# A top-32 attention stage of a four-image transformer: the query tiles of each image from the last to the first

## The chip, the cores and the metric

The kernel runs on one core of a Trainium2 chip. The metric is device microseconds (us) of one execution. A core has a matmul engine (TensorE, PE in the rows; PEld is its weight load), a vector engine (VectorE, DVE), an activation engine (ScalarE, ACT), a general engine (GpSimd, POOL) and an engine that issues transfers (SyncE, SP). Each engine runs its own list of instructions in order; semaphores tie them together.

## The reference, cut to what matters

The input is four images of 512 tokens with a class token in front, 256 features. Two layers follow the first token attention: a causal attention with a mixture of experts, then a causal attention that keeps only the 32 largest scores of each query, with a second mixture of experts. The change lies in the second layer's attention and in the gate of its experts:

```
scores = jnp.einsum('bhqd,bhkd->bhqk', q, k) / math.sqrt(D_HEAD)      # 16 heads of 16
scores = jnp.where(causal, neg_inf, scores)
vals, idx = jax.lax.top_k(scores, K_S)                                # K_S = 32
masked = jnp.put_along_axis(jnp.full_like(scores, -jnp.inf), idx, vals, axis=-1, inplace=False)
attn = jax.nn.softmax(masked, axis=-1)
out = jnp.einsum('bhqk,bhkd->bhqd', attn, v)
y = out @ Wo.T + bo
h = h + y
gate_logits = selu(layernorm(h) @ gate_wi + gate_bi) @ gate_wo + gate_bo
topv, topi = jax.lax.top_k(gate_logits, 2)
```

## The kernel before, in words

The program runs its stages one after the other with a barrier between them. The stage in question is `attend_top` (from line 776). Everything ahead of it and behind it (dispatch to the last experts, the gather and the store of the output) stays as it is.

**Tiles, units, rounds.** The 2048 token queries are 16 tiles of 128, four per image. Tile J of an image (J = 0 to 3) covers the image's queries 128 J to 128 J + 127. A tile is 16 units: four head groups g by four strips of 32 queries. A unit holds 4 heads by 32 queries on 128 partitions, and its rows are as wide as the causal mask lets them be: 33, 65, 97, 129 keys for the strips of J = 0, up to 417, 449, 481, 513 for J = 3 (`place` line 897, `keys` line 902). So J = 0 is the narrow tile and J = 3 the wide one. Units are worked in pairs; a pair is a round (128 rounds, 8 per tile). With the class tokens there are 17 steps T: T = 0 the class tokens, T = 1 to 16 the tiles in the order of the work.

**One round.** PE makes the scores (`scores`, line 1044), two rounds ahead. DVE takes the eight largest (`largest`, L1383), POOL negates the maximum (`negate`, L1312), ACT makes the exponentials (`expo`, L1193 and L1195), DVE removes the 32 largest in four takes of eight (L1391 and L1401) with three searches between them (L1396), POOL subtracts what is left (`subtract`, L1327), PE transposes (`turn`, L1078), ACT copies out (`turned`, L1205). Every second round PE multiplies with the values (`values`, L1092), ACT copies the result (`values_out`, L1213) and PE turns it back (`turn_back`, L1102).

**Follow-up.** When a tile's contexts are whole, each tile goes through two chains of small steps on PE, ACT, POOL and DVE. NORMED: denominators, scale, turn_context, context_out, project_out, sum_copy, residual (POOL, L999 and L1001), moments (DVE, L1414), normalise, turn_normed, normed_out. ROUTED: hidden_0, hidden_out_0, hidden_1, join_0, hidden_out_1, join_1, route, logits_out, add_bias, search (PE L1143 and L1152, ACT L1259 to L1266, POOL L1016, L1019 and L1027, DVE L1421 and L1423). All matmuls of the follow-up share one bank of PSUM, `ps_x`, which a step gets only when the step before it in the bank has been copied out (`bank_free`, line 965).

**Where a step stands.** A planner (lines 922 to 963) runs when the program is built. It gives each round a width in time, `0.8 + 0.0083 * keys` per unit, splits it in two halves, and puts each step into the first half at which its forerunner should be done. After the last round it goes on with halves of 10 us. In a round k, `follow(k, 0)` stands after the searches for the maxima of the next round on DVE and after `negate` on POOL, ahead of the exponentials on ACT and ahead of the transposes on PE; `follow(k, 1)` stands at the round's end. Steps of one half stand on POOL in the order join_0, join_1, add_bias, scale, residual, normalise.

**Loads.** SP loads queries, keys and values per image and head group (lines 1031 to 1040). The load for the next image waits until the last tile of the image before has made its scores (queries, keys) or its value products (values) of that group.

Of the kernel before, what the change touches and what calls it, by code (L numbers as in the profile page):

```python
# [775 lines left out]
def attend_top(c, tag, w_out, gate, idx, weight):  # L776
# [24 lines left out]
    with c.stage() as st:  # L801
# [95 lines left out]
        def place(U):  # L897

            n, v = U // PER_TILE, U % PER_TILE
            return n // NQ, n % NQ, v // 4, n % NQ * 4 + v % 4  # L900

        def keys(U):
            return 1 + QS * (place(U)[3] + 1)
# [72 lines left out]
            return step_of.get((name, 2 * k + half))  # L976

        def tile(T):
            return T - 1 if T else NT

        def rows(T):
            return P if T else B
# [6 lines left out]
        def scale(eng, T):  # L989
            n = tile(T)  # L990
            eng.wait_ge(rden_ok, T)
            eng.tensor_tensor(c.ctx[:, n, :].rearrange("p (h d) -> p h d", d=HD), raw_ctx[:, n % 2, :, 0:HD],
                              rden[:, n % 2, :].rearrange("p (h a) -> p h a", a=1).broadcast_to([P, NH, HD]),
                              ALU.mult).then_inc(scale_ok, 1)

        def add_residual(eng, T):
# [46 lines left out]
        def _(pe):  # L1043
            def scores(U):
# [1 line left out]
                q, k = qs[g], ks[g]  # L1046
                own = keys(U) - QS
                base = bank(U)
                if j == 0:
                    pe.wait_ge(loaded[g], 16 * NLOADS * (b + 1))  # L1050
                if before[U] is not None:
                    pe.wait_ge(e_ok, before[U] + 1)
# [29 lines left out]
            def values(m):  # L1082
                b, J, g, _ = place(4 * m)
                v = vs[g]
                if J == 0:
                    pe.wait_ge(v_loaded[g], 16 * 2 * (b + 1))
                pe.wait_ge(t_out, 4 * m + 4)
                pe.wait_ge(tail_ok, m + 1)
                for ch in range(J + 1):
                    for h in range(HG):  # L1090
                        lanes = slice(QS * h, QS * h + QS)
                        pe.matmul(ps_pv[lanes, :], v[:, ch, lanes], prob_t[:, m % 2, ch, h, :],  # L1092
                                  start=ch == 0, stop=False)
                for h in range(HG):
                    lanes = slice(QS * h, QS * h + QS)
                    mm = pe.matmul(ps_pv[lanes, P - QS:P], v[0:1, J + 1, lanes], tail_t[:, m % 2, lanes],
                                   start=False, stop=True)
                mm.then_inc(pv_mm, 1)
# [281 lines left out]
        def _(dve):  # L1380
# [21 lines left out]
                ins.then_inc(left_ok if step == 6 else pick, 1)  # L1402

            def denominators(T):
                n = tile(T)
                dve.wait_ge(back_ok, G * T)
                if T >= 3:
                    dve.wait_ge(scale_ok, T - 2)
                dve.reciprocal(rden[:, n % 2, :], raw_ctx[:, n % 2, :, HD]).then_inc(rden_ok, 1)

            def moments(T):
                r, n = rows(T), tile(T)
# [1452 lines left out]
```

## Time and profile before

| | us |
|---|---|
| median of three runs | 2110.85 (2108.46 to 2111.05) |
| the profiled execution | 2116.56 |
| its span in the trace | 2114.8 |
| first tile's first removal (DVE) | at 1187.66 |
| end of the last round (DVE) | at 2030.66 |
| from there to the end of the last search of the stage | 42.0 |

Times inside the trace are us from the span's start. A row of the timeline has start, duration, engine, line, operation, output and inputs, shape, and in square brackets how long the engine sat idle just before and which instruction it waited for. The granted clock (PEclk) is the share of full speed at which TensorE ran.

### The profile page before, as it was taken

To read this page: it belongs to the slowest core of one execution; us is meant where nothing else is said; L and a number is where in the kernel's file an instruction comes from. 1 tells how busy PE (TensorE), PEld (TensorE's weight loads), DVE (VectorE), ACT (ScalarE), POOL (GpSimd) and SP (SyncE) were. 2 spreads that over 40 slices of the span, in tenths; PEclk is the share of its full clock that TensorE was granted. 3 is DMA by queue.
4 is the path that set the end of the run, shared out by engine and by line. 5 is a ranking of instruction groups with operands and counts; after the bars stand their busy time and mean duration, and the time that the engine had idled before them with its cause. 6 is when DMAs were issued, how large, how long until landed. Compare 5 with 4: busy or idle time off the path is not lost. (4 is left out here: it accounts for less than half of the span.)

```text
span 2114.8 us, 35166 instructions
## 1 busy us (share of the span) xinstructions
PE 1455.6 (69%) x10396; PEld 857.9 (41%) x10397; DVE 1481.7 (70%) x4798; ACT 829.2 (39%) x2059; POOL 571.3 (27%) x1028
## 2 busy tenths in 40 slices
PE   6488897958888622999957266666666665666651
PEld 3122234524444421666623144444454444444440
DVE  3578885647777630111157599989998999899945
ACT  2166665214555400222224244345444444444430
POOL 4100000320000014000053145454554554455520
PEclk9699999978999955999979556666776677667765
DMA  5572220352331501111145400110011001100001
GB/s 162 172 260 77 70 80 9 95 153 80 75 76 40 246 23 68 45 45 45 45 152 161 123 2 8 49 26 1 9 48 27 1 12 46 25 2 1 1 1 41
DMA packets 87485, 137.61 MB, mean 65 GB/s; under 512 B 9720, under 2 KB 68000, under 8 KB 85540
## 3 DMA queue, kind: packets, MB, share of 16 engines
q1 hardware_dynamic: 84068, 127.38, 20.5%
q0 software_dynamic: 3264, 8.41, 1.2%
q8 instruction: 69, 1.13, 0.2%
q14 instruction: 84, 0.69, 0.1%
HBM read 82.50 MB, written 53.76 MB: 64 GB/s over the span
## 5 line engine op out<-in xcount | busy, mean ns | idle before, releaser
L1401 DVE MATCH_REPLACE8 top_left<-top_next,top_left 128x65 f32<-128x65 f32 (+15 forms) x768 | 322.1, 427 | 0.0
L1396 DVE MAX8 top_next<-top_left 128x8 f32<-128x65 f32 (+15 forms) x768 | 300.6, 432 | 0.0
L1327 POOL TENSOR_TENSOR top_e<-top_e,top_left 128x129 f32<-128x129 f32 (+15 forms) x256 | 190.9, 767 | 209.2 <-DVE top_left L1401 209.0
L1193 ACT ACTIVATE top_e<-top_ps_s,top_neg_max 128x129 f32<-128x129 f32 (+15 forms) x256 | 125.1, 489 | 286.8 <-POOL top_neg_max L1312 277.2
L667 DVE TENSOR_REDUCE tok_rowmax<-tok_ps_s 128x1 f32<-128x512 f32 x256 | 167.1, 688 | 44.6 <-PE tok_ps_s L509 42.0
L1078 PE MATMUL top_ps_pt<-ident,top_e 128*128 128x128 f32 x640 | 144.0, 352 | 73.7 <-issue 47.6
L1954 DVE TENSOR_TENSOR moe_hid<-moe_act_gate,moe_ps_h 128x512 f32<-128x512 f32 x39 | 26.8, 688 | 220.3 <-ACT moe_act_gate L1915 220.3
L667 DVE TENSOR_REDUCE rot_rowmax<-rot_ps_s 128x1 f32<-128x128 f32 (+3 forms) x256 | 115.6, 487 | 47.1 <-PE rot_ps_s L512 43.2
L640 ACT ACTIVATE tok_et<-tok_ps_st 128x1024 f32<-128x1024 f32 x128 | 124.5, 1021 | 54.3 <-PE tok_ps_st L543 54.1
L1854 PE MATMUL moe_ps_h<-moe_w,moe_rows_t 128*128 x312 | 142.5, 600 | 0.4 <-issue 0.4
L1078 PEld LDWEIGHTS top_ps_pt<-ident,top_e 128*128 128x128 f32 x640 | 100.3, 181 | 96.0 <-issue 91.0
L509 PE MATMUL tok_ps_s<-tok_ks,tok_qs 96*128 96x512 bf16 x256 | 103.2, 415 | 39.3 <-DMA tok_ks<-k_parts 29.5
L1061 PE MATMUL top_ps_s<-top_ks,top_qs 96*32 96x1 bf16 (+7 forms) x1024 | 80.0, 331 | 69.4 <-DMA top_ks<-k_parts 40.7
L1143 PE MATMUL top_ps_x<-gate_x_t,gate_wi 128*128 128x128 f32 (+1 forms) x528 | 109.8, 389 | 21.4 <-ACT gate_high L1263 11.7
L1759 POOL DMA_INDIRECT moe_xs<-ctx,row x34 | 33.4, 982 | 328.8 <-issue 328.8
L640 ACT ACTIVATE rot_et<-rot_ps_st 128x1024 f32<-128x1024 f32 (+3 forms) x128 | 88.0, 703 | 82.9 <-PE rot_ps_st L546 82.8
L1383 DVE MAX8 top_raw<-top_ps_s 128x8 f32<-128x129 f32 (+15 forms) x256 | 100.5, 432 | 25.8 <-PE top_ps_s L1063 25.7
L1092 PE MATMUL top_ps_pv<-top_prob_t,top_vs 128*32 128x128 f32 x1280 | 69.8, 366 | 70.8 <-ACT top_prob_t L1205 70.8
L1143 PEld LDWEIGHTS top_ps_x<-gate_x_t,gate_wi 128*128 128x128 f32 x528 | 102.9, 299 | 28.4 <-issue 16.0
L1205 ACT ACTIVATE top_prob_t<-top_ps_pt 128x128 f32<-128x128 f32 (+3 forms) x256 | 103.4, 432 | 27.5 <-PE top_ps_pt L1078 27.1
L1391 DVE MATCH_REPLACE8 top_left<-top_e 128x129 f32<-128x129 f32 (+15 forms) x256 | 107.5, 427 | 0.3 <-issue 0.3
L1312 POOL TENSOR_SCALAR top_neg_max<-top_raw 128x1 f32<-128x1 f32 x256 | 53.5, 213 | 167.3 <-DVE top_raw L1383 164.2
(343 smaller groups left out, 3170.1 us busy)
## 6 DMA issues: line engine op xcount, KB each, us to landing
moe_w<-in_moe_w SPq DMA_DIRECT2D x3, 4096.0 KB, 24.2
moe_xs<-zeros SPq DMA_DIRECT2D x1, 5120.0 KB, 20.9
last_xs<-zeros SPq DMA_DIRECT2D x1, 5120.0 KB, 33.8
moe_rows<-moe_xs SPq DMA_DIRECT2D x40, 128.0 KB
moe_ys<-moe_y SPq DMA_DIRECT2D x38, 128.0 KB, 1.7
v_rows<-tok_va SPq DMA_DIRECT2D x4, 1024.0 KB, 5.1
tok_vs<-v_rows SPq DMA_DIRECT2D x16, 256.0 KB
v_rows<-rot_va SPq DMA_DIRECT2D x4, 1024.0 KB, 5.0
```

The costliest lines, as they stand in the source:

```text
L509: mm = pe.matmul(ps_s[:, u % 2, 0:keys(qt)], lhs, k[0:PARTS * HD, h, k0:k0 + keys(qt)], start=True, stop=not causal)
L640: act.activation(et[:, kt % 2, 2 * pr:2 * pr + 2, q_from(kt):], ps_st[:, 2 * pr:2 * pr + 2, q_from(kt):], ACT.Exp).then_inc(exp_ok, 1)
L667: dve.tensor_reduce(rowmax[:, g % 2, u:u + 1], ps_s[:, u % 2, 0:keys(qt)], AX_X, ALU.max).then_inc(max_ok, 1)
L1078: mm = pe.transpose(ps_t[:, U % 2, ch * P:ch * P + P], e[:, U % KEPT, ch * P:ch * P + P], c.ident[:, :])
L1143: mm = pe.matmul(out[:, i * P:i * P + r], gate_wi[:, ch, f * P:f * P + P], x_t[:, ch, 0:r], start=ch == 0, stop=ch == DC - 1)
L1193: act.activation(e[:, U % KEPT, 0:keys(U)], row(U), ACT.Exp, bias=neg_max[:, U % 4:U % 4 + 1]).then_inc(e_ok, 1)
L1205: act.activation(prob_t[:, m % 2, 0:J + 1, :, QS * (U % 4):QS * (U % 4) + QS], ps_t[:, U % 2, 0:P * (J + 1)].rearrange("p (c h q) -> p c h ...
L1327: pool.tensor_tensor(e[:, U % KEPT, 0:w], e[:, U % KEPT, 0:w], left[:, U % 4, 0:w], ALU.subtract).then_inc(prob_ok, 1)
L1391: dve.match_replace(left[:, U % 4, 0:w], e8[:, U % 4, :], e[:, U % KEPT, 0:w], 0.0).then_inc(pick, 1)
L1396: dve.max(next8[:, U % 2, step // 2, :], left[:, U % 4, 0:keys(U)]).then_inc(pick, 1)
L1401: ins = dve.match_replace(left[:, U % 4, 0:w], next8[:, U % 2, step // 2 - 1, :], left[:, U % 4, 0:w], 0.0)
L1854: mm = pe.matmul(ps_h[:, k % 2, half, :], rows_t[:, k % 2, ch, :], w1[:, ch, bass.ds(e, 1), half * S:half * S + S].rearrange("p a n -> p ( ...
```

## The change

Tile order within an image is turned round: the tiles of an image are worked as J = 3, 2, 1, 0. `place` maps a round to its tile by the turned order, `tile` maps a step T to the row of the tile in `h` and `ctx`, the waits for a new image's loads stand at the new first tile, and the two buffers of contexts and denominators are counted by the order of the work. The planner's rules and costs are the same; since its widths follow the rounds, it places the steps anew.

```diff
         def place(U):
 
             n, v = U // PER_TILE, U % PER_TILE
-            return n // NQ, n % NQ, v // 4, n % NQ * 4 + v % 4
+            J = NQ - 1 - n % NQ
+            return n // NQ, J, v // 4, J * 4 + v % 4
...
         def tile(T):
-            return T - 1 if T else NT
+
+            return (T - 1) // NQ * NQ + NQ - 1 - (T - 1) % NQ if T else NT
...
         def scale(eng, T):
             n = tile(T)
             eng.wait_ge(rden_ok, T)
-            eng.tensor_tensor(c.ctx[:, n, :].rearrange("p (h d) -> p h d", d=HD), raw_ctx[:, n % 2, :, 0:HD],
-                              rden[:, n % 2, :].rearrange("p (h a) -> p h a", a=1).broadcast_to([P, NH, HD]),
+            eng.tensor_tensor(c.ctx[:, n, :].rearrange("p (h d) -> p h d", d=HD), raw_ctx[:, (T - 1) % 2, :, 0:HD],
+                              rden[:, (T - 1) % 2, :].rearrange("p (h a) -> p h a", a=1).broadcast_to([P, NH, HD]),
...
-                if j == 0:
+                if J == NQ - 1 and j % 4 == 0:
                     pe.wait_ge(loaded[g], 16 * NLOADS * (b + 1))
...
-                if J == 0:
+                if J == NQ - 1:
                     pe.wait_ge(v_loaded[g], 16 * 2 * (b + 1))
...
-                dve.reciprocal(rden[:, n % 2, :], raw_ctx[:, n % 2, :, HD]).then_inc(rden_ok, 1)
+                dve.reciprocal(rden[:, (T - 1) % 2, :], raw_ctx[:, (T - 1) % 2, :, HD]).then_inc(rden_ok, 1)
```

In the changed program the lines behind `tile` have numbers higher by two. Three places show what the planner makes of the new order.

**The end of the stage on PE.** The rows begin with the value products of the last quad of units (L1092 before, L1094 now). L1152/L1154 is route, L1102/L1104 turn_back, L1109/L1111 turn_context, L1120/L1122 project_out, L1128/L1130 turn_normed, L1143/L1145 hidden. Before:

```order
L1092 MATMUL top_ps_pv<-top_prob_t,top_vs 32x128 x16
L1096 MATMUL top_ps_pv<-top_tail_t,top_vs 32x32 x4
L1152 MATMUL top_ps_x<-gate_wo,gate_hid 128x256 x8
L1102 MATMUL top_ps_pv<-ident,top_pv_rows 128x128
L1109 MATMUL top_ps_x<-ident,ctx 128x128 x2
L1120 MATMUL top_ps_x<-top_wo,top_ctx_t 128x256 x2
L1128 MATMUL top_ps_x<-ident,ctx 128x128 x2
L1143 MATMUL top_ps_x<-gate_x_t,gate_wi 128x128 x8
L1143 MATMUL top_ps_s<-gate_x_t,gate_wi 128x128 x8
L1152 MATMUL top_ps_x<-gate_wo,gate_hid 128x256 x8
```

Now:

```order
L1094 MATMUL top_ps_pv<-top_prob_t,top_vs 32x128 x4
L1098 MATMUL top_ps_pv<-top_tail_t,top_vs 32x32 x4
L1154 MATMUL top_ps_x<-gate_wo,gate_hid 128x256 x8
L1104 MATMUL top_ps_pv<-ident,top_pv_rows 128x128
L1130 MATMUL top_ps_x<-ident,ctx 128x128 x2
L1145 MATMUL top_ps_x<-gate_x_t,gate_wi 128x128 x16
L1111 MATMUL top_ps_x<-ident,ctx 128x128 x2
L1154 MATMUL top_ps_x<-gate_wo,gate_hid 128x256 x8
L1122 MATMUL top_ps_x<-top_wo,top_ctx_t 128x256 x2
L1130 MATMUL top_ps_x<-ident,ctx 128x128 x2
L1145 MATMUL top_ps_x<-gate_x_t,gate_wi 128x128 x8
L1145 MATMUL top_ps_s<-gate_x_t,gate_wi 128x128 x8
```

Behind the last value products stood the route of step 15 and then step 16 alone. Now there stand the route of step 14, turn_normed, both hidden halves and the route of step 15, and step 16's project_out comes behind that route.

**A residual on POOL in the wide tile of the second image.** L1327/L1329 is subtract, L1312/L1314 negate, L1016 and L1019 (now L1018 and L1021) a join, L999 and L1001 (now L1001 and L1003) the residual, L1333 (now L1335) the begin of normalise, which waits for DVE's moments of the same step. Before, a residual stands behind the negates of its round, here in the tile J = 2:

```order
L1327 TENSOR_TENSOR top_e<-top_e,top_left 128x289
L1327 TENSOR_TENSOR top_e<-top_e,top_left 128x321
L1312 TENSOR_SCALAR top_neg_max<-top_raw 128x1 x2
L1320 MEMSET top_e 128x31
L999 TENSOR_TENSOR top_summed<-top_summed,top_bo 128x256
L1001 TENSOR_TENSOR h<-h,top_summed 128x256
```

Now, in the tile J = 3 of the second image (the same piece comes twice there, and twice in the fourth image):

```order
L1329 TENSOR_TENSOR top_e<-top_e,top_left 128x417
L1329 TENSOR_TENSOR top_e<-top_e,top_left 128x449
L1314 TENSOR_SCALAR top_neg_max<-top_raw 128x1 x2
L1322 MEMSET top_e 128x31
L1018 TENSOR_SCALAR gate_lifted<-gate_grown 128x512
L1021 TENSOR_TENSOR gate_hid<-gate_lifted,gate_high 128x512
L1001 TENSOR_TENSOR top_summed<-top_summed,top_bo 128x256
L1003 TENSOR_TENSOR h<-h,top_summed 128x256
L1335 TENSOR_SCALAR top_spread<-top_mv 128x1
```

A join stands between the negates and the residual, and moments on DVE stands in the middle of the same round.

## Rows read from the trace of the kernel before

**Rows 1.** The page, part 1: busy time, share of the span, instructions.
```profile
PE 1455.6 (69%) x10396; PEld 857.9 (41%) x10397; DVE 1481.7 (70%) x4798; ACT 829.2 (39%) x2059; POOL 571.3 (27%) x1028
```
**Rows 2.** Windows by tile: length, busy PE, PEld, DVE, ACT, POOL, clock, DMA share, GB/s.
```profile
1187.66:1220.25 32.59, 14.50 (x202) 6.87 (x202) 24.13 (x194) 12.16 (x59) 10.42 (x45) 0.50 0.25 72
...
1320.94:1401.15 80.21, 49.88 (x450) 35.72 (x450) 75.81 (x203) 31.86 (x94) 36.26 (x59) 0.64 0.20 48
1401.15:1431.75 30.60, 23.09 (x268) 14.75 (x268) 25.05 (x199) 15.83 (x70) 14.82 (x49) 0.66 0.04 10
1431.75:1472.61 40.86, 25.70 (x291) 17.55 (x290) 40.83 (x198) 19.52 (x73) 20.43 (x53) 0.63 0.01 2
...
sum 843.00, PE 540.26 PEld 380.45 DVE 802.37 ACT 378.75 POOL 413.62; mean PE 33.77 PEld 23.78 DVE 50.15 ACT 23.67 POOL 25.85
```
**Rows 3.** Waits of DVE from 1187.6 to 2030.66: us, times, longest.
```profile
DVE top_raw L1383 <- PE top_ps_s L1063: 19.4, 12, 3.8
DVE top_stats L1414 <- POOL h L1001: 7.5, 4, 1.9
DVE gate_top L1421 <- POOL gate_logits L1027: 7.2, 6, 1.3
```
**Rows 4.** Timeline at the start of the stage: first load, first maxima.
```profile
1173.60 1.27 SPq L182 DMA_DIRECT2D top_qs<-q_parts  x3
...
1186.45 0.33 DVE L1383 MAX8 top_raw<-top_ps_s 128x8 f32<-128x33 f32 x2 [6.28 <-PE top_ps_s L1063]
```
**Rows 5.** Timeline in the narrow tile of the fourth image: a route on PE, DVE behind it.
```profile
1832.44 6.26 PE L1152 MATMUL top_ps_x<-gate_wo,gate_hid 128*128 128x256 f32 x16
...
1839.17 0.27 DVE L1383 MAX8 top_raw<-top_ps_s 128x8 f32<-128x97 f32 x1 [3.75 <-PE top_ps_s L1063]
```
**Rows 6.** Timeline in the wide tile of the second image: POOL's residual and DVE's moments.
```profile
1584.94 0.72 POOL L999 TENSOR_TENSOR top_summed<-top_summed,top_bo 128x256 f32<-128x256 f32 x1
1585.74 0.72 POOL L1001 TENSOR_TENSOR h<-h,top_summed 128x256 f32<-128x256 f32 x1
...
1586.49 0.43 DVE L1414 BATCH_NORM_STATS2 top_stats<-h 128x6 f32<-128x256 f32 x1 [1.88 <-POOL h L1001]
```
**Rows 7.** Timeline, hidden to second join of step 15 at the end of the stage.
```profile
2021.24 3.78 PE L1143 MATMUL top_ps_x<-gate_x_t,gate_wi 128*128 128x128 f32 x16
...
2027.93 1.51 POOL L1016 TENSOR_SCALAR gate_lifted<-gate_grown 128x512 f32<-128x512 f32 x1 [4.23 <-ACT gate_grown L1266]
...
2029.58 1.27 POOL L1019 TENSOR_TENSOR gate_hid<-gate_lifted,gate_high 128x512 f32<-128x512 f32 x1
...
2035.46 1.27 POOL L1019 TENSOR_TENSOR gate_hid<-gate_lifted,gate_high 128x512 f32<-128x512 f32 x1
```
**Rows 8.** Timeline: last take of the last round, then step 16 to its last search.
```profile
2029.98 0.68 DVE L1401 MATCH_REPLACE8 top_left<-top_next,top_left 128x513 f32<-128x513 f32 x1
...
2045.84 2.04 PE L1120 MATMUL top_ps_x<-top_wo,top_ctx_t 128*128 128x256 f32 x4 [0.56 <-ACT top_ctx_t L1229]
...
2047.92 0.38 ACT L1237 ACTIVATE top_summed<-top_ps_x 128x256 f32<-128x256 f32 x1 [2.23 <-PE top_ps_x L1120]
...
2051.43 0.69 PE L1128 MATMUL top_ps_x<-ident,ctx 128*128 128x128 f32 x2 [3.54 <-DVE ctx L1008]
...
2064.58 6.25 PE L1152 MATMUL top_ps_x<-gate_wo,gate_hid 128*128 128x256 f32 x16 [6.47 <-DVE gate_hid L1019]
...
2072.28 0.42 DVE L1423 FIND_INDEX8 gate_top_at<-gate_top,gate_logits 128x8 uint32<-128x256 f32 x1
```
**Rows 9.** Windows around two routes: step 16 in the tail, step 5 in the middle.
```profile
2064.50:2070.90 6.40, 6.25 (x16) 4.78 (x16) 0.03 (x1) 0.03 (x1) 0.00 (x0) 0.59 0.00 0
...
1480.40:1484.20 3.80, 3.71 (x18) 3.28 (x19) 3.77 (x12) 0.00 (x0) 3.54 (x8) 1.00 0.00 0
```
**Rows 10.** Timeline in a narrow tile: from a quad's last subtract to its values_out.
```profile
1408.79 0.81 POOL L1327 TENSOR_TENSOR top_e<-top_e,top_left 128x97 f32<-128x97 f32 x2
...
1412.57 0.28 ACT L1213 ACTIVATE top_pv_rows<-top_ps_pv 128x128 f32<-128x128 f32 x1 [1.08 <-PE top_ps_pv L1096]
```

More of the change, by code:

```diff
@@ L1404, in denominators @@
             def denominators(T):
-                n = tile(T)
                 dve.wait_ge(back_ok, G * T)
```

## Prediction

> **What bounds the kernel now.** I read the busy times first, then the stage by tiles, then what DVE waited for, and last the timeline at the places where it waited (an end is start plus duration). Over the whole program no engine is full: DVE is busy 70% of the span, PE 69% [rows 1]. Inside the top-32 stage it is otherwise. The 16 tiles take 843.0 us from the first removal to the last, and DVE works for 802.4 of them (their sum, [rows 2]); PE, next, works 540.3. The reader is to see that DVE sets the time here and that only its 40.6 idle us can be won between those two points. A tile of middle width has none of them (40.83 busy of 40.86). They lie at the two ends of an image: 8.5 us in the first, narrow tile of the stage, 5.6 in the narrow tile of the second image, 4.4 in the first wide tile [rows 2]. DVE's waits say what for: 19.4 us for scores from PE, 7.5 for POOL's residual, 7.2 for POOL's logits [rows 3].
>
> Three sorts of idle time, then. At the start the narrow rounds use up groups of queries and keys faster than they are loaded. In later narrow rounds a long follow-up step holds PE: a route of 6.26 us, and behind it DVE stands 3.75 us for scores [rows 5]. In wide rounds DVE comes to a follow-up step before POOL has done the one it needs: 1.88 us for a residual [rows 6]. Outside the 843 us lie the wait for the first load (issued at 1173.60, first maxima at 1186.45 [rows 4]) and the tail: the last take ends at 2030.66, the last search at 2072.70, 42.0 us in which DVE hardly works [rows 8].
>
> **The change part by part.** No instruction is added or taken away, each unit keeps its width, so DVE's 802.4 us stay. What moves is the idle time and the tail.
>
> *Start of the stage.* The first round needs all of group 0 in either order, so the first load's wait stays: nothing. A narrow tile keeps DVE busy for 25 us [rows 2], a wide one 75.8, so groups 1 to 3, used every second round, now have some 19 us each. The 8.5 us go. Bounds: all of it goes, or some 2 us of class-token follow-up stay.
>
> *Loads of the next image.* They now go out while the narrow tile runs. Group 0 can leave when that tile begins and is first used six of its eight rounds later: 6 x 25.05 / 8 = 18.8 us. At the start, with all groups queued together, it took 12.9 us from the first issue to the first maxima [rows 4]. Six us of cover: nothing. If that cover fails, PE and then DVE stand at each of three borders (a rival below).
>
> *Narrow rounds.* A narrow round is 25.05 / 8 = 3.1 us of DVE. Before, the wide tile's follow-up fell on them; now that of the tiles J = 2 and J = 1 does, and with it the two hidden halves in place of a route. PE has 6.26 - 3.75 = 2.5 us of room in such a round [rows 5]; a hidden half takes 3.78 [rows 7]. One of the two halves falls behind value products, where that room holds: 1.3 us of stall per image. hidden_out takes ACT 2.9 us (from the end of hidden at 2025.02 to the join at 2027.93 [rows 7]) ahead of the exponentials: between 0 and 2.9, and I take the middle, 1.5, since a round leaves ACT about half free (15.83 busy of 30.60 [rows 2]). In images two and four the planner also puts join_0 and hidden_out_1 into one half of a narrow round: ACT waits for POOL's 2.9 us join and then works 2.9, against a round of 3.1: 2.7 more, and 0.9 for the second join in POOL's queue. Per image 2.8, 6.4, 2.8, 6.4: 18.4 us. Bounds: 0, if all fits, and 28, if it goes as with the route.
>
> *Wide rounds.* This is the dearest part between the ends. Where DVE's moments stand in the same half as POOL's residual, DVE waits 1.88 us [rows 6]. In the changed order a join stands between (second listing of the change), 1.51 + 1.27 us with its gap 2.9 [rows 7]: 1.88 + 2.9 = 4.75 us. That is so at two places in the second image and two in the fourth: 19.0. The class tokens' residual in the first image: 1.9. Two searches in the third image behind logits of the same half, 1.2 each: 2.4 (7.2 us in 6 waits before, [rows 3]). Tiles J = 2: three searches, 3.8. Together 27.1. Bounds: 12, if the joins are through when DVE comes, and 30.
>
> Idle time between the ends: 18.4 + 27.1 = 45.5 us in place of 40.6: **5 us more**.
>
> *The tail.* Before, step 15 had only its second hidden_out, join and route left after the last round, in the shadow of the last wide quad. Now the last tile is narrow, its eight rounds give step 15 too little time, and the first listing shows what is left: route of step 14, turn_normed, both hidden halves and route of step 15, and only then step 16's project_out. All of it goes through one bank, one step at a time. From the end of the last round, in order:
> - the join of step 14 stands on POOL ahead of the last two subtracts: 1.5 us;
> - last subtract to the end of values_out in a narrow tile: 1412.85 - 1408.79 = 4.1 us [rows 10]; sum_copy of step 15 behind it on ACT, 0.4 [rows 8]: 6.0;
> - route of step 14, which waits for that copy: 6.25 us at the tail's clock [rows 9], and 0.4 for logits_out: 12.7;
> - turn_normed 0.7 [rows 8] and the copy of its result with gaps, as long again: 14.1;
> - hidden_0 to the end of join_1, with nothing in its way but itself: 2036.73 - 2021.24 = 15.5 [rows 7]: 29.6;
> - route of step 15, 6.25, and its copy, 0.4 with a gap: 36.4;
> - step 16 from project_out to its last search, unchanged: 2072.70 - 2045.84 = 26.9 [rows 8]: 63.3.
>
> Against 42.0: 21.3 more. A few DVE instructions (the moments, 0.43 us the longest [rows 6], and a search) fall behind the last round, which ends some 1.5 us earlier for it. **The tail costs 20 us.** Bounds: 13 and 24.
>
> The route is the term that hangs on TensorE's clock. In the tail it took 6.25 us at a granted clock of 0.59, mostly the lower level of 1.2 GHz, after 6.47 us without work [rows 8, 9]; in the middle of the stage a route took 3.71 us at 1.00, the level of 2.4 GHz [rows 9]. The new tail has PE waiting between its bursts, so I take the tail's rows. The Trainium skill (TensorE: Matmul & The Clock Gate, section HAM oscillation — how this bites in real kernels) says that an engine that pauses between bursts of matmuls falls back to the lower clock and begins the next burst cold; by that rule the move is paid at the slow price twice, and the trace agrees. At the fast price the two routes and one hidden half would give back about 2 x 2.5 + 1.9 (half of 3.78 [rows 7]) = 7 us, and the sum would be 13.
>
> **The sum.** 5 + 20 = 25 us. The profiled execution took 2116.56, 5.7 more than the median of the runs, 2110.85; I set the change against the median: **2136 us**, 1.2% slower.
>
> **The rivals.**
> *Warm tail.* PE keeps its higher clock through step 15: 7 us less, 2129. For it: hidden_1 follows hidden_0 closely. Against it: 0.59 in rows 9.
> *Free narrow rounds.* The follow-up fits into the narrow rounds without stalls: 18 us less, 2118. For it: the heavier route has left the narrow rounds. Against it: the join ahead of hidden_out in one half.
> *Faster: POOL is early.* The narrow rounds are free and the joins in the wide rounds are done before DVE comes, so each of the four waits stays at 1.9: idle time 16 us in place of 40.6, which is 24 won, and with the tail's 20 about 2107, faster by 4. It decides at one point: POOL must begin these joins at least 2.9 us earlier, that is ahead of the negates of their round, and the listing has them behind. So it has a small chance.
> *Late loads.* The next image's loads take twice as long as the first group did, because value loads and four groups crowd into some 30 us: 25.8 - 18.8 = 7 us at each of three borders, 21 more: 2157.
> That the order would not change is excluded by the listings; in either order the tiles are all worked.
>
> **How the numbers follow.** The sum as it stands (2124 to 2148, half its spread from the narrow rounds, half from the tail) has 0.70; the warm tail 0.10, free narrow rounds 0.07, POOL early 0.05, late loads 0.08. A measurement of this kernel can tell about 0.2%, 4.2 us, from no change. Faster: only the early POOL, 0.05. Same: the low edge of free narrow rounds with a short tail, 0.05. Slower: 0.90. The range reaches down to the free narrow rounds and up to most of the way to late loads: 2117 to 2152.
>
> **What would show it.** Right: the wait of DVE at L1416 (moments) for POOL grows from 1.9 to over 4 us at four places; the waits for scores in the first tile are gone; from the last round's end to the last search some 63 us, with two routes of over 5 us ahead of step 16's project_out. Wrong: a tail under 55 us; idle time between the ends under 30 us; PE waiting for loads of keys at the borders of images, which would be the late loads; or DVE's work no longer near 802 us, which nothing here foresees.

## The result, and the profile after

The changed kernel takes 2140.95 us (median of six runs, 2138.56 to 2144.77); the kernel before, timed beside it, 2110.72. The ratio is 1.0146 with a 95% interval of 1.0133 to 1.0159: 30 us, or 1.5%, slower. The forecast was 2136 with a range of 2117 to 2152. In the two profiled executions the spans differ by less, 2141.7 against 2114.8 us, 27 us, and this difference is what the traces can account for.

Part 1 of the page answers to [rows 1]; DVE's work is the same to 0.1 us (1481.7 before):

```profile
PE 1474.0 (69%) x10396; PEld 868.3 (41%) x10397; DVE 1481.6 (69%) x4798; ACT 828.2 (39%) x2059; POOL 571.2 (27%) x1028
```

So the loss is idle time. The windows say where. Columns as in [rows 2]; the stretches are the whole from the first removal to the last, the stage's first tile (J = 3), the wide tile of the second image, the narrow tiles of the second and the fourth image, and the stretch from the last removal to the last search:

```profile
1187.63:2036.25 848.62, 549.59 (x5461) 383.00 (x5454) 800.12 (x3157) 373.77 (x1280) 407.98 (x862) 0.65 0.07 19
...
1187.63:1264.18 76.55, 44.51 (x394) 28.42 (x386) 74.46 (x196) 24.87 (x78) 25.49 (x52) 0.51 0.10 30
...
1390.30:1478.73 88.43, 55.57 (x471) 41.49 (x470) 76.97 (x205) 35.69 (x106) 41.67 (x66) 0.71 0.03 8
...
1578.57:1609.92 31.35, 21.47 (x245) 15.54 (x246) 25.68 (x198) 18.05 (x76) 14.69 (x49) 0.61 0.43 105
...
2006.69:2036.25 29.56, 18.95 (x227) 13.71 (x228) 24.59 (x195) 16.63 (x72) 15.38 (x45) 0.67 0.01 2
2036.25:2099.12 62.87, 36.12 (x148) 28.27 (x147) 8.38 (x24) 15.82 (x52) 12.14 (x15) 0.71 0.00 1
```

The tail of the kernel before, beside the last row:

```profile
2030.66:2072.70 42.04, 23.79 (x122) 18.43 (x122) 6.96 (x19) 11.88 (x37) 6.86 (x8) 0.72 0.00 1
```

The first row: 848.62 - 800.12 = 48.5 us of idle DVE between the ends, 40.6 before. The last: a tail of 62.9 us, 42.0 before, at much the same granted clock (0.71, 0.72 before). In the trace the stretch from the first removal to the last grew by 5.6 us (DVE worked 2.3 us less in it, 1.4 of them because follow-up moved behind its end) and the tail by 20.8. Together that is 26.4 of the 27 us. The first removal stands at the same time as before (1187.63): the stage's first load went out 1.5 us earlier (1172.13 against 1173.60), for no reason that lies in the change, and from it to the first removal the wide rows took 15.5 us where the narrow ones took 14.1.

What DVE waited for between the ends, against [rows 3] (moments is L1415: `denominators` ahead of it lost a line, so behind it the numbers are higher by one, not by two, and the prediction's L1416 is this line):

```profile
DVE top_stats L1415 <- POOL h L1003: 23.1, 6, 4.9
DVE top_left L1393 <- ACT top_e L1195: 9.8, 6, 2.1
DVE gate_top L1422 <- POOL gate_logits L1029: 9.2, 9, 1.2
DVE top_raw L1385 <- PE top_ps_s L1065: 4.3, 7, 1.5
```

The wait for scores has fallen from 19.4 to 4.3 us, the wait for POOL's residual has risen from 7.5 to 23.1. One of its six, in the second image's wide tile, in the timeline:

```profile
1447.53 1.51 POOL L1018 TENSOR_SCALAR gate_lifted<-gate_grown 128x512 f32<-128x512 f32 x1
1449.19 1.26 POOL L1021 TENSOR_TENSOR gate_hid<-gate_lifted,gate_high 128x512 f32<-128x512 f32 x1
1450.41 0.72 POOL L1001 TENSOR_TENSOR top_summed<-top_summed,top_bo 128x256 f32<-128x256 f32 x1
...
1451.21 0.72 POOL L1003 TENSOR_TENSOR h<-h,top_summed 128x256 f32<-128x256 f32 x1
1451.96 0.43 DVE L1415 BATCH_NORM_STATS2 top_stats<-h 128x6 f32<-128x256 f32 x1 [4.87 <-POOL h L1003]
```

The reader is to see POOL at work with hardly a gap on four operations, the join and then the residual, and DVE standing for all of them. The same 4.87 us stand at four places (1407.60, 1451.96, 1835.73, 1880.10).

The tail in the timeline, the steps that [rows 8] have only once, for step 16:

```profile
2041.30 5.43 PE L1154 MATMUL top_ps_x<-gate_wo,gate_hid 128*128 128x256 f32 x16 [0.76 <-ACT top_summed L1239]
...
2047.23 0.72 POOL L1029 TENSOR_TENSOR gate_logits<-gate_scaled,gate_bo 128x256 f32<-128x256 f32 x1 [4.47 <-ACT gate_scaled L1276]
...
2049.08 1.51 POOL L1010 TENSOR_SCALAR ctx<-h,top_mv,top_rstd 128x256 f32<-128x256 f32 x1 [0.17 <-issue]
...
2050.65 0.44 PE L1130 MATMUL top_ps_x<-ident,ctx 128*128 128x128 f32 x2 [3.81 <-POOL ctx L1010]
2051.65 3.65 PE L1145 MATMUL top_ps_x<-gate_x_t,gate_wi 128*128 128x128 f32 x16 [0.56 <-ACT gate_x_t L1246]
2057.65 3.01 PE L1145 MATMUL top_ps_x<-gate_x_t,gate_wi 128*128 128x128 f32 x16 [2.35 <-ACT gate_high L1265]
2067.03 6.22 PE L1154 MATMUL top_ps_x<-gate_wo,gate_hid 128*128 128x256 f32 x16 [2.85 <-POOL gate_hid L1021]
2073.82 1.10 PE L1122 MATMUL top_ps_x<-top_wo,top_ctx_t 128*128 128x256 f32 x4 [0.57 <-ACT gate_scaled L1276]
...
2091.13 6.12 PE L1154 MATMUL top_ps_x<-gate_wo,gate_hid 128*128 128x256 f32 x16 [6.47 <-DVE gate_hid L1021]
```

Two routes and two hidden halves ahead of step 16's project_out, as forecast. What was not forecast is the second and third row: POOL's add_bias of step 14 stands ahead of step 15's normalise, so turn_normed waits 3.81 us behind the end of a route, for a result that has nothing to do with it.

### The profile page after: what moved, and what is told of

The parts are those of the page before. It is cut to its first block and busy times, and to the rows that moved or that the text cites. A ratio compares the mean times of both kernels' runs of the same rounds, so it can differ in the third digit from the quotient of the medians.

```text
span 2141.7 us, 35166 instructions
## 1 busy us (share of the span) xinstructions
PE 1474.0 (69%) x10396; PEld 868.3 (41%) x10397; DVE 1481.6 (69%) x4798; ACT 828.2 (39%) x2059; POOL 571.2 (27%) x1028
## 5 line engine op out<-in xcount | busy, mean ns | idle before, releaser
L1403 DVE MATCH_REPLACE8 top_left<-top_next,top_left 128x449 f32<-128x449 f32 (+15 forms) x768 | 321.8, 426 | 0.0
L1398 DVE MAX8 top_next<-top_left 128x8 f32<-128x449 f32 (+15 forms) x768 | 300.5, 431 | 0.0
L1329 POOL TENSOR_TENSOR top_e<-top_e,top_left 128x513 f32<-128x513 f32 (+15 forms) x256 | 191.0, 767 | 239.8 <-DVE top_left L1403 239.8
L1195 ACT ACTIVATE top_e<-top_ps_s,top_neg_max 128x513 f32<-128x513 f32 (+15 forms) x256 | 125.5, 490 | 316.9 <-POOL top_neg_max L1314 313.0
L1080 PE MATMUL top_ps_pt<-ident,top_e 128*128 128x128 f32 x640 | 153.6, 368 | 116.3 <-issue 55.2
L1145 PE MATMUL top_ps_x<-gate_x_t,gate_wi 128*128 128x128 f32 (+1 forms) x528 | 112.4, 396 | 16.8 <-ACT gate_high L1265 12.2
L1094 PE MATMUL top_ps_pv<-top_prob_t,top_vs 128*32 128x128 f32 x1280 | 72.6, 378 | 73.3 <-ACT top_prob_t L1207 73.3
L1063 PE MATMUL top_ps_s<-top_ks,top_qs 96*32 96x385 bf16 (+7 forms) x1024 | 81.5, 336 | 48.4 <-DMA top_ks<-k_parts 30.6
L1207 ACT ACTIVATE top_prob_t<-top_ps_pt 128x512 f32<-128x512 f32 (+3 forms) x256 | 103.7, 434 | 28.4 <-PE top_ps_pt L1080 28.2
L1145 PEld LDWEIGHTS top_ps_x<-gate_x_t,gate_wi 128*128 128x128 f32 x528 | 105.1, 305 | 22.8 <-issue 16.5
L1385 DVE MAX8 top_raw<-top_ps_s 128x8 f32<-128x513 f32 (+15 forms) x256 | 100.2, 431 | 11.3 <-PE top_ps_s L1065 11.3
L1393 DVE MATCH_REPLACE8 top_left<-top_e 128x513 f32<-128x513 f32 (+15 forms) x256 | 107.4, 427 | 0.3 <-issue 0.3
L1154 PE MATMUL top_ps_x<-gate_wo,gate_hid 128*128 128x256 f32 (+1 forms) x272 | 92.8, 515 | 19.0 <-POOL gate_hid L1021 8.8
```

Source lines behind the costliest of these rows:

```text
L1080: mm = pe.transpose(ps_t[:, U % 2, ch * P:ch * P + P], e[:, U % KEPT, ch * P:ch * P + P], c.ident[:, :])
L1145: mm = pe.matmul(out[:, i * P:i * P + r], gate_wi[:, ch, f * P:f * P + P], x_t[:, ch, 0:r], start=ch == 0, stop=ch == DC - 1)
L1195: act.activation(e[:, U % KEPT, 0:keys(U)], row(U), ACT.Exp, bias=neg_max[:, U % 4:U % 4 + 1]).then_inc(e_ok, 1)
L1207: act.activation(prob_t[:, m % 2, 0:J + 1, :, QS * (U % 4):QS * (U % 4) + QS], ps_t[:, U % 2, 0:P * (J + 1)].rearrange("p (c h q) -> p c h ...
L1329: pool.tensor_tensor(e[:, U % KEPT, 0:w], e[:, U % KEPT, 0:w], left[:, U % 4, 0:w], ALU.subtract).then_inc(prob_ok, 1)
L1393: dve.match_replace(left[:, U % 4, 0:w], e8[:, U % 4, :], e[:, U % KEPT, 0:w], 0.0).then_inc(pick, 1)
```

## Experiments

All ten runs are below. The kernel before had medians of 2110.5 to 2111.7 us in the timings beside them. The table has what their profiled executions show, worked out from the windows of each (length less DVE's busy time; last removal to last search), beside the time and the ratio to the kernel before that was timed with it.

| run | median us | ratio, 95% | idle between ends | tail |
|---|---|---|---|---|
| before | 2110.72 | | 40.6 | 42.0 |
| after | 2140.95 | 1.0146 (1.0133 to 1.0159) | 48.5 | 62.9 |
| e1_residual_first | 2127.77 | 1.0079 (1.0065 to 1.0094) | 35.1 | 63.3 |
| e2_normalise_first | 2136.28 | 1.0118 (1.0099 to 1.0137) | 48.4 | 56.8 |
| e3_last_ends_wide | 2128.26 | 1.0085 (1.0070 to 1.0099) | 47.8 | 49.5 |
| e4_last_image_only | 2135.15 | 1.0116 (1.0099 to 1.0134) | 35.4 | 69.9 |
| e5_fill_tail | 2135.32 | 1.0110 (1.0093 to 1.0127) | 48.0 | 56.6 |
| e8_mended | 2117.98 | 1.0033 (1.0022 to 1.0045) | 32.4 | 53.4 |
| e6_mid_first | 2108.67 | 0.9983 (0.9971 to 0.9995) | 34.4 | 42.0 |
| e7_mid_first_all | 2115.27 | 1.0017 (1.0004 to 1.0029) | 45.4 | 40.4 |
| e9_before_fill | 2108.15 | 0.9987 (0.9978 to 0.9997) | 40.0 | 36.7 |
| e10_mid_fill | 2102.04 | 0.9950 (0.9937 to 0.9964) | 34.6 | 36.7 |

### The join ahead of the residual

The changed kernel with POOL's part of `follow` in another order:

```diff
             def follow(k, half):
+                if (T := due("residual", k, half)) is not None and T < LAST:
+                    if T == 0:
+                        pool.wait_ge(c.upper_in, UPPER)
+                    add_residual(pool, T)
                 if (T := due("join_0", k, half)) is not None and T < LAST:
                     join(pool, T, 0)
...
-                if (T := due("residual", k, half)) is not None and T < LAST:
-                    if T == 0:
-                        pool.wait_ge(c.upper_in, UPPER)
-                    add_residual(pool, T)
```

> The changed order, with one thing different: in a half-round POOL works the residual ahead of a join instead of behind it. This moves something at five places only, all in wide tiles (two in the second image, one in the third, two in the fourth). Theory (the join ahead of the residual is what DVE's moments wait for): each of the four waits of 4.87 us goes back to some 1.9 us, the fifth of 1.57 goes or shrinks; 4 x 3.0 = 12 us, so 2129 us, ratio to the kernel before 1.009. Rival 1 (the moments wait for project_out and sum_copy, and the join only happens to run meanwhile): the waits stay above 4 us and the time stays at 2141. Rival 2 (the wait is passed on: route, which now gets its second half 1.5 us later, holds PE and then DVE): the moments' waits shrink, but DVE's waits for scores or for logits grow by as much, 2138 to 2141.

Measured: 2127.77 us, 13.2 less than the changed kernel. The same place in its timeline:

```profile
1442.93 0.73 POOL L1003 TENSOR_TENSOR h<-h,top_summed 128x256 f32<-128x256 f32 x1
...
1443.69 0.43 DVE L1415 BATCH_NORM_STATS2 top_stats<-h 128x6 f32<-128x256 f32 x1 [1.88 <-POOL h L1003]
```

The wait is 1.88 us again, as in [rows 6], and DVE's waits for this residual fall from 23.1 to 11.1 us in sum; those for scores rise by only 0.8. The theory stands: the join was what the moments waited for, not the matmul ahead of the residual, and nothing passed the wait on. One part of the expectation missed: the fifth wait, in the third image, stayed (1.59 us for 1.57). Idle time fell by 13.4 us in all; beyond the 12, three of the four searches that had waited 0.79 us no longer wait.

### What stands in the tail

First POOL's queue: normalise ahead of add_bias. The two share one half-round in the whole program, behind the last round. (The edit also puts one scale ahead of an add_bias in the third image; DVE's idle time between the ends stayed, 48.4 for 48.5 us.)

```diff
                     join(pool, T, 1)
-                if (T := due("add_bias", k, half)) is not None and T < LAST:
...
                         normalise(pool, T)
+                if (T := due("add_bias", k, half)) is not None and T < LAST:
```

> The changed order, with POOL working normalise ahead of add_bias where both stand in one half-round. That is so at one place in the whole program: after the last round, where step 15's normalise stood behind step 14's add_bias, which waits for step 14's route. Theory (this is the queue that the prediction of the tail missed): turn_normed of step 15 comes some 3.5 us earlier, the time from the last round's end to the last search goes from 62.9 to about 59.5, 2137.5 us. Rival (route of step 14 holds the bank, so turn_normed can't come earlier than route's end and its copy): less than 1 us, 2140 to 2141.

Measured: 2136.28, 4.7 less; the tail 6.1 less. Its PE:

```profile
2042.30 5.39 PE L1154 MATMUL top_ps_x<-gate_wo,gate_hid 128*128 128x256 f32 x16 [0.76 <-ACT top_summed L1239]
...
2048.25 0.41 PE L1130 MATMUL top_ps_x<-ident,ctx 128*128 128x128 f32 x2 [0.46 <-ACT gate_scaled L1276]
2049.23 2.02 PE L1145 MATMUL top_ps_x<-gate_x_t,gate_wi 128*128 128x128 f32 x16 [0.56 <-ACT gate_x_t L1246]
2053.61 2.02 PE L1145 MATMUL top_ps_x<-gate_x_t,gate_wi 128*128 128x128 f32 x16 [2.36 <-ACT gate_high L1265]
2063.00 5.29 PE L1154 MATMUL top_ps_x<-gate_wo,gate_hid 128*128 128x256 f32 x16 [2.85 <-POOL gate_hid L1021]
```

turn_normed waits 0.46 us in place of 3.81; that is the 3.4 us expected. The surprise is the next two rows: the same matmuls of the hidden halves take 2.02 us each, against 3.65 and 3.01 in the changed kernel, and route 5.29 against 6.22. Taking one pause of PE away made the work next behind it faster too. (Further on, step 16's hidden halves were slower, 3.75 and 2.70 us for 3.40 and 1.95.)

Not all of this shortens the tail. The second hidden half, hidden_1, is not what the steps behind it wait for: ACT copies it out only when POOL's join of the first half is through. In the changed kernel hidden_1 ended at 2060.66, the join at 2061.12, and ACT began behind the join:

```profile
2059.86 1.26 POOL L1021 TENSOR_TENSOR gate_hid<-gate_lifted,gate_high 128x512 f32<-128x512 f32 x1
...
2061.21 1.14 ACT L1261 ACTIVATE gate_low<-top_ps_x,gate_less_bi 128x128 f32<-128x128 f32 x4 [3.09 <-POOL gate_hid L1021]
```

From the begin of hidden_1 to that of turn_context it is 5.88 us in both kernels. So the tail's 6.1 us are the pause, 1.6 from the first half and 0.9 from the route, with little change behind them. What the two experiments on the order of images say of the tail comes next, then a test of this.

The order of tiles became a table, `place` and `tile` reading from it, and the waits for a new image's loads standing at its first entry:

```diff
+        ORDER = ((3, 2, 1, 0), (3, 2, 1, 0), (3, 2, 1, 0), (2, 1, 0, 3))
...
-            J = NQ - 1 - n % NQ
+            J = ORDER[n // NQ][n % NQ]
...
-                if J == NQ - 1 and j % 4 == 0:
+                if J == ORDER[b][0] and j % 4 == 0:
```

> The changed order in images one to three; the last image worked as J = 2, 1, 0, 3, so that the stage ends on a wide tile again. The two rounds with a join ahead of a residual are still there in the last image (they stand in its J = 3 as well). Theory (the tail costs 20 us because a narrow last tile leaves step 15 nearly whole for the end): from the last round's end to the last search 42 us again in place of 62.9, the idle time between the ends stays within 4 us of 48.5; 2120 us, ratio 1.0045. Rival (the tail is only a shift: with a wide tile last the follow-up of step 15 runs beside the rounds and costs DVE there what it saved behind them): 2130 or more, with the idle time between the ends over 58 us.

And the other way about:

```diff
+        ORDER = ((0, 1, 2, 3), (0, 1, 2, 3), (0, 1, 2, 3), (3, 2, 1, 0))
```

> The order of the kernel before in images one to three, the changed order in the last alone. The start, the narrow rounds of images one to three and their wide rounds are those of before, and no join stands ahead of a residual. Theory (the tail is nearly all of the loss): 62 us from the last round's end to the last search in place of 42, idle time between the ends within 4 us of the 40.6 of before; 2131 us, ratio 1.0097. Rival (the tail is half of the loss, the rest being spread over all images): 2121 to 2126.

Measured: e3 2128.26, 12.7 less than the changed kernel where 21 were expected; e4 2135.15, 24 more than the kernel before where 21 were. Both windows of each, from first removal to last and the tail, e3:

```profile
1185.36:2033.93 848.57, 556.31 (x5470) 391.25 (x5462) 800.73 (x3160) 376.16 (x1287) 412.08 (x868) 0.65 0.07 19
2033.93:2083.47 49.54, 26.97 (x138) 21.77 (x138) 7.78 (x21) 14.63 (x46) 8.91 (x9) 0.68 0.00 0
```

and e4:

```profile
1184.29:2020.48 836.19, 534.03 (x5436) 371.62 (x5437) 800.80 (x3157) 371.88 (x1271) 403.16 (x858) 0.66 0.08 19
2020.48:2090.33 69.85, 39.21 (x158) 30.71 (x156) 8.38 (x23) 18.54 (x61) 17.61 (x19) 0.69 0.00 0
```

In e3 the idle time between the ends is unchanged (47.8), so the rival, a mere shift of the cost, falls; the tail gives back 13.3 us, not 21. By the trace the reason is one row, which no run tests by itself: step 15's second hidden half stands behind the last value products there, not ahead of the last quad's transposes as in the kernel before (2.02 us at 2027.38, 3.3 us ahead of the last round's end). It begins 6.1 us behind that end, and join and route follow it:

```profile
2040.07 3.02 PE L1147 MATMUL top_ps_x<-gate_x_t,gate_wi 128*128 128x128 f32 x16
```

e4 missed the other way. Between the ends it has 35.4 us of idle time, 5.2 less than the kernel before: turned round alone, the last image is cheaper inside (5.3 us of idle time for 8.9; the rest of the 5.2 lies in images that were not changed). But its tail is 69.9 us: the planner leaves step 14's two joins and the second hidden_out between them, and step 15's project_out, for the time behind the last round, where the changed kernel has them ahead of its end. Route of step 14 begins 10.3 us behind the last removal (2030.74), in the changed kernel 5.1. So the tail of an order that ends narrow is 21 to 28 us longer, by how far the planner has come when the rounds end, and in e4 more than the whole loss is tail. Of the 21, a wide last tile behind three turned images gives 13 back; 7.5 stay.

Now the clock. The changed kernel with matmuls that nobody needs ahead of five waits of the tail:

```diff
+        FILL = {('turn_normed', 15): 9, ('hidden_1', 15): 6, ('route', 15): 7, ('turn_normed', 16): 9, ('route', 16): 16}
...
+            def fill(step, T):
+                for _ in range(FILL.get((step, T), 0)):
+                    pe.matmul(ps_t[:, 0, 0:D], c.ident[:, :], gate_wo[:, 0, :], start=True, stop=True)
...
+                fill("route", T)
                 pe.wait_ge(hid_ok, 2 * T + 2)
```

> The changed order, with extra matmuls (128x256, identity by a weight tile, into a bank that nobody reads any more) on PE ahead of five of its waits behind the last round: 9 ahead of step 15's turn_normed (it idled 3.81 us there), 6 ahead of hidden_1 (2.35), 7 ahead of route (2.85), 9 ahead of step 16's turn_normed (3.54), 16 ahead of its route (6.47). They fill some 60% of each wait at 0.23 us each (a route's 16 took 3.71 at full clock) and fit in at 0.39 too (6.22). Theory (the tail's matmuls are slow because PE has paused before them, and the prediction was right to price them cold): the two hidden halves of step 15 fall from 3.65 and 3.01 to about 2.0, its route from 6.22 to about 3.7, step 16's first hidden half from 3.40 to 2.0 and its route from 6.12 to 3.7; 1.6 + 1.0 + 2.5 + 1.4 + 2.4 = 9 us less, 2132. Rival (these matmuls are slow for themselves, or the fillers run as slowly): nothing is won, 2141 to 2146.

Measured: 2135.32, 5.6 less; the tail 6.3 less. PE (L1110 are the fillers) with the second join on POOL, and the window of the tail:

```profile
2048.19 2.02 PE L1154 MATMUL top_ps_x<-gate_x_t,gate_wi 128*128 128x128 f32 x16 [0.56 <-ACT gate_x_t L1256]
...
2052.64 1.95 PE L1154 MATMUL top_ps_x<-gate_x_t,gate_wi 128*128 128x128 f32 x16
...
2058.89 4.65 PE L1110 MATMUL top_ps_pt<-gate_wo,ident 128*128 128x256 f32 x14
...
2060.63 1.26 POOL L1023 TENSOR_TENSOR gate_hid<-gate_lifted,gate_high 128x512 f32<-128x512 f32 x1
...
2063.38 3.62 PE L1164 MATMUL top_ps_x<-gate_wo,gate_hid 128*128 128x256 f32 x16
...
2076.98 7.07 PE L1110 MATMUL top_ps_pt<-gate_wo,ident 128*128 128x256 f32 x32
2083.89 3.62 PE L1164 MATMUL top_ps_x<-gate_wo,gate_hid 128*128 128x256 f32 x16
```

```profile
2032.79:2089.37 56.58, 47.86 (x242) 39.62 (x241) 8.38 (x23) 15.83 (x52) 12.14 (x15) 0.89 0.00 0
```

Every matmul step named fell to the expected value, and the tail's granted clock rose from 0.71 to 0.89. The route of step 15 by itself, in the changed kernel and here:

```profile
2067.03:2073.25 6.22, 6.22 (x16) 4.75 (x16) 0.00 (x0) 0.00 (x0) 0.00 (x0) 0.59 0.00 0
```

```profile
2063.38:2067.00 3.62, 3.62 (x17) 2.85 (x15) 0.00 (x0) 0.00 (x0) 0.00 (x0) 1.00 0.00 0
```

Of the 9 us expected some 6 arrived. One us of the rest was not there to be won: it was counted for hidden_1, which the route does not wait for (see e2). Another 1.4 went because a filler was sized wrongly: 0.23 us is one record of a route, and the trace has two records for one such matmul (seven of them stand as x14), so that each took 0.44 to 0.66 us. Ahead of step 15's route the fillers kept PE until 2063.54, while POOL's second join had ended at 2061.89, and so that route began only 0.2 us earlier in the tail than in the changed kernel. The last fillers (7.07 us in a wait of 6.47) cost 0.3.

Then all three at once, the two exchanges on POOL and the fillers but for those that the second made needless:

```diff
+        FILL = {('turn_normed', 15): 0, ('hidden_1', 15): 6, ('route', 15): 7, ('turn_normed', 16): 9, ('route', 16): 16}
```

> The changed order with three things at once: residual ahead of joins, normalise ahead of add_bias, and the fillers of the tail but for those ahead of step 15's turn_normed (where the wait is gone). Theory (the three losses stand beside each other, none hides another): 13 us for the joins, 5 for normalise, some 6 for what is left cold: 2117 us, ratio 1.003, about the kernel before. Rival (the parts overlap): 2122 or more.

Measured: 2117.98, 23.0 less than the changed kernel and close to the theory's 2117. The two exchanges have 13.2 and 4.7 of it by their own runs; 5 are left for the fillers, which have no run of their own with the exchanges (the tail is 3.3 us shorter than in e2). What remains against the kernel before is 6 to 7 us in the medians. In the two traces nothing remains: from the first removal to the last search 885.5 us here, 885.0 before.

### Other orders, and the kernel before with a filled tail

```diff
+        ORDER = ((1, 0, 2, 3), (0, 1, 2, 3), (0, 1, 2, 3), (0, 1, 2, 3))
```

> The order of the kernel before but for the first image, which is worked as J = 1, 0, 2, 3. Theory (the start's idle time comes from narrow rounds that use up groups of keys faster than they arrive): a tile of middle width gives each group some 9 us in place of 6, the 8.3 us of idle time in the first tile fall under 2, the rest (borders, wide rounds, tail) stays as before; 2103 us, ratio 0.9965. Rival (the narrow tile behind it takes up a follow-up step that it did not have, or the wait for loads only moves): 2108 to 2111.

```diff
+        ORDER = ((1, 0, 2, 3), (1, 0, 2, 3), (1, 0, 2, 3), (1, 0, 2, 3))
```

> All four images worked as J = 1, 0, 2, 3. No join stands ahead of a residual in a wide round, and the tail ends on J = 2, 3 as in the kernel before. Theory (a long follow-up step behind a wide tile stalls DVE only where the rounds are too narrow to hide it): the route of an image's last tiles now falls into rounds of 4.6 us in place of 3.1 and costs less; the idle time between the ends falls from 38.6 to about 20 and the time to 2092, ratio 0.991. Rival (the narrow tile stalls just as much wherever it stands): 2102 to 2106.

Measured: e6 2108.67, 0.9983 of the kernel before, a third to a half of what was expected and in the rival's range; e7 2115.27, slower, and outside the rival's range as well. The first two tiles of e6 and, under them, the second image's first two of e7:

```profile
1181.07:1221.45 40.38, 19.64 (x242) 10.56 (x242) 40.24 (x195) 14.95 (x60) 16.54 (x48) 0.54 0.19 58
1221.45:1249.32 27.87, 22.31 (x244) 15.72 (x245) 24.36 (x195) 15.49 (x76) 11.56 (x50) 0.50 0.01 2
```

```profile
1394.13:1436.51 42.38, 28.43 (x306) 18.78 (x306) 41.18 (x200) 18.43 (x68) 22.46 (x54) 0.60 0.03 8
1436.51:1468.52 32.01, 21.22 (x246) 15.60 (x247) 24.63 (x195) 18.00 (x76) 14.08 (x49) 0.61 0.00 1
```

In e6 the start's wait is gone (0.1 us idle in a first tile of middle width, 8.5 in the narrow one of [rows 2]), and 3.5 came back in the narrow tile behind it; the stretch is 6.6 us shorter in the trace. In e7 the theory fell: the tile J = 1 does take the long route (6.49 us at 1404.04) with 1.2 us of idle time, but the narrow tile behind it now gets the two hidden halves and stands 7.4, more than the 5.6 that the narrow tile had before. Its PE in that tile:

```profile
1443.43 3.75 PE L1147 MATMUL top_ps_x<-gate_x_t,gate_wi 128*128 128x128 f32 x16 [0.44 <-ACT gate_x_t L1248]
...
1455.98 3.76 PE L1147 MATMUL top_ps_x<-gate_x_t,gate_wi 128*128 128x128 f32 x16 [0.76 <-ACT top_ctx_t L1233]
```

In every trace of this study each narrow tile stands for some time, 1.4 to 8.5 us, wherever it is in its image. Behind the start the waits name PE or ACT; that a long step of the follow-up is the cause everywhere is the likely reading, and no run shows it.

Last the fillers in the tail of the kernel before, first alone, then with the order of e6:

```diff
+        ORDER = ((0, 1, 2, 3), (0, 1, 2, 3), (0, 1, 2, 3), (0, 1, 2, 3))
+        FILL = {('turn_context', 16): 5, ('turn_normed', 16): 7, ('route', 16): 12}
```

> The order of the kernel before in all images, and extra matmuls on PE ahead of three waits of step 16 behind the last round: 5 ahead of turn_context (it idled 2.77 us there), 7 ahead of turn_normed (3.54), 12 ahead of route (6.47). In the run that filled the changed order's tail one such matmul took 0.45 us, so they take 2.3, 3.2 and 5.4 us. Theory (the slow matmuls in the tail of the kernel before come from PE's pauses as well, as the prediction had it for both kernels): project_out falls from 2.04 to 1.1, turn_normed from 0.69 to 0.4, the first hidden half from 3.64 to 2.0, route from 6.25 to 3.6; 5.4 us less, 2105.5, ratio 0.9975. Rival (the fillers come late and hold up what they were to speed up): no gain, 2110 to 2113.

```diff
-        ORDER = ((0, 1, 2, 3), (0, 1, 2, 3), (0, 1, 2, 3), (0, 1, 2, 3))
+        ORDER = ((1, 0, 2, 3), (0, 1, 2, 3), (0, 1, 2, 3), (0, 1, 2, 3))
```

> The same fillers with the first image worked as J = 1, 0, 2, 3. Theory (start and tail are far apart, and the gains add): 2 to 6 us for the start, 5.4 for the tail, 2101 to 2104, ratio 0.996. Rival (one of the two is noise): as the fillers alone or as the start alone, 2105 to 2109.

Measured: e9 2108.15, e10 2102.04. In both the tail is 36.7 us in place of 42.0, that is the 5.4 expected; e10's window:

```profile
2020.71:2057.42 36.71, 28.80 (x170) 23.33 (x170) 6.96 (x18) 11.88 (x37) 6.86 (x8) 0.91 0.00 1
```

e9's median shows only 2.3 of it and lies between the theory's 2105.5 and the rival's 2110. e10 is the fastest kernel of this study: 0.995 of the kernel before, with an interval of 0.9937 to 0.9964, 39 us ahead of the changed order. Its 8.4 us are more than e6 and e9 have together (2 to 3 each) and less than the 12 that the traces give for both places; the medians don't settle how the gain divides.

## Why the prediction was right, and where it was off

**Start of the stage: right.** Idle time in the first tile is 2.1 us, of it 2.0 for the moments of the class tokens, the bound named. Left out was that a wide first pair needs 1.4 us more from the first load to the first removal.

**Loads of the next image: right.** PE's only waits for keys lie in the first tile (26.3 and 4.3 us); at the borders there is none.

**Narrow rounds: right in sum, 14.6 us for 18.4.** The four tiles have 2.3, 5.7, 1.6 and 5.0 where 2.8, 6.4, 2.8 and 6.4 stood, with the same alternation. But the releaser was ACT more than PE: 9.8 us of DVE's waits were for exponentials, 4.3 for scores (0.7 of these in a tile J = 1). One detail was read wrongly: join_0 and hidden_out_1 stand in two halves of one round, not in one half; the cost was 3.3 us a time, for 3.6.

**Wide rounds: right in mechanism, short by 5.** The four moments behind join and residual measured 4.87 each for 4.75, and e1 shows their cause. The class tokens' 2.0, the third image's two searches and the J = 2 searches (1.2 each) came as forecast. Missed were four searches of 0.79 in the wide tiles of images two and four, and a residual of 1.57 in the third. So 27.1 became 32.3, and with the narrow rounds' 4 too many and 1.6 in small gaps the idle time came out at 48.5 for 45.5. Two slips in the sum itself: 1.88 + 2.9 is 4.78, not 4.75, and the lower bound of 12 doesn't follow from its terms, which with early joins make 7.5 + 1.9 + 2.4 + 3.8 = 15.6, the 16 of the rival in which POOL is early.

**The tail: right in sum (62.9 for 63.3) by errors that cancel.** The join that I let delay the last subtracts by 1.5 us was done before them. Route of step 14 took 5.43 for 6.25, project_out 1.10 for 2.04, step 16 as a whole 25.3 for 26.9. Against that, the step "turn_normed 0.7 and the copy of its result with gaps" left out that normalise stands on POOL behind add_bias, which waits for the route: 3.4 us, shown by e2. I had followed the tail on PE's queue and its bank, and not down POOL's. That the sum came within 0.4 us is luck.

**The clock: right in the main.** The prediction took the slow price for what follows a pause of PE, for both routes alike. The one behind the longer pause, step 15's, paid it (6.22 us at 0.59, between the levels of 1.2 and 2.4 GHz and near the lower one); step 14's, 0.76 us behind other work, took 5.43 at 0.68. e5 shows it from the other side: with the pauses filled the two routes behind fillers take 3.62 us, step 15's at a granted clock of 1.00, and the tail's clock is 0.89. The Trainium skill's rule (TensorE: Matmul & The Clock Gate, section HAM oscillation — how this bites in real kernels), that an engine that pauses between bursts begins the next one cold, agrees with these rows. It does not hold for each pause here: in e2 hidden_1 took 2.02 us behind 2.36 us without work. The warm tail as a rival had it that PE stays warm without help; it did not.

The forecast of 2136 lay 5 us under the median. Two of the five are in the traces, 27 us for 25: 3 us more idle time between the ends, and one less in the tail and in what DVE did ahead of it. The other three are the difference between the traces (27) and the medians (30): the profiled execution of the kernel before lay 5.8 us above its median, that of the changed kernel 2.5. The other runs show the same. Set against the kernel before, the stretch from the first removal to the last search comes out 3 to 6 us better in the traces than the time does in the medians, in all but e7. All are set against that one execution, so its excess is the likely reason; no run shows where it lies.

## What to carry to other kernels

Before an order of work is turned round, ask what the last piece hides: a wide last piece covers the follow-up of the one before, a narrow one leaves it bare, and here the tail was 20.8 of the 26.4 us that the traces account for. A step of a chain stands in the queues of several engines: follow it down each of them, since a step put behind another that waits for something else (normalise behind add_bias, residual behind a join) costs the whole of that wait, and exchanging the two lines took 5 and 13 us off. The serial tail on TensorE was paid here for the most part at less than the full clock, and matmuls that compute nothing, put into its waits, took back a part (5.3 us of 42.0 in e9). Size them from the trace so that they do not outlast the wait, and count only steps that something waits for.

## What the hardware showed that was not expected

Taking away a pause of 3.4 us on TensorE (e2) brought the two hidden halves that follow from 3.65 and 3.01 us to 2.02 each, and the tail became 6.1 us shorter: the price of this pause was nearly twice its length.

The program ahead of the stage, the same in all these kernels, wanders: the stage's first load went out between 1166.36 (e6) and 1173.60 us (before) in the profiled executions, and the twelve runs of e6 lie between 2101.64 and 2113.97. A few us in a median of such runs are therefore less sure than the same few read between two points of one trace.
